# Attention outputs of the second half read from a carried state

## The edit

The state of a unit is the sum, over the 128 tokens of its first half, of slot exponentials times values (64 x 128 for each head). It is made on TensorE ahead of the slot scores, copied by ScalarE, and multiplied with the slot weights of the second half. So the third block of token weights, second-half tokens against first-half tokens, is not computed, nor masked, nor multiplied with the values. The two heads' outputs stand in two banks, the projected output has another bank, and some operations of ScalarE and VectorE change places.

```diff
-        ps_vg, ps_o = ps[:, 2:4, :], ps[:, 2, :]
+        ps_vg = ps[:, 2:4, :]
         ps_aw = ps[:, 4:6, 0:384]
+        ps_state = ps[:, 4, 384:512]
...
-            return 4 if u == LAST else 7
+            return {LAST - 1: 7, LAST: 4}.get(u, 6)
+
+        def o_bank(u, h):
+
+            return 2 if h == 0 else 6 if u == LAST else 7
+
+        def out_tile(u, h, tt):
+            return ps[:, o_bank(u, h), tt * P:(tt + 1) * P]
...
                 def slot_scores(u):
                     b = u % B
                     after(pe, ve_qet, u)
+                    after(pe, ve_acc, u - 1)
                     pe.wait_ge(ac_es, u + 1)
                     pe.wait_ge(ve_at, 2 * u + 2)
                     heads = [slice(h * M, (h + 1) * M) for h in range(2)]
@@ -345,6 +353,18 @@
                         mm = pe.matmul(ps_p[m, P:T], es[:, b % 2, P + h * M:P + (h + 1) * M], at[:, h, T:T + P], start=False, stop=True)
                     mm.then_inc(pe_p, 1)
 
+                def carried_state(u):
+
+                    b = u % B
+                    after(pe, ac_state, u)
+                    pe.wait_ge(ac_es, u + 1)
+                    pe.wait_ge(ve_at, 2 * u + 1)
+                    pe.wait_ge(ac_val, TT * u + 1)
+                    for h in range(2):
+                        m = slice(h * M, (h + 1) * M)
+                        mm = pe.matmul(ps_state[m, :], es[:, b % 2, m], val[:, b % 2, 0, h * DK:(h + 1) * DK], start=True, stop=True)
+                    mm.then_inc(pe_state, 1)
...
                 def token_weights(u):
                     b = u % B
                     pe.wait_ge(ve_qet, u + 1)
+                    pe.wait_ge(ac_state, u + 1)
                     for h in range(2):
                         m = slice(h * M, (h + 1) * M)
                         e = es[m, b % 2, T:2 * T]
-                        pe.matmul(ps_aw[:, h, 0:T], e[:, 0:P], qeT[m, 0:T], start=True, stop=True)
+                        pe.matmul(ps_aw[:, h, 0:P], e[:, 0:P], qeT[m, 0:P], start=True, stop=True)
                         pe.matmul(ps_aw[:, h, T:T + P], e[:, P:T], qeT[m, P:T], start=True, stop=True).then_inc(pe_w2, 1)
 
-                def outputs(u):
-                    b = u % B
-                    pe.wait_ge(ac_val, TT * (u + 1))
+                def carried_outputs(u):
+
                     if u < LAST:
                         pe.wait_ge(ac_val, TT * (u + 1) + 1)
                         pe.wait_ge(ac_th, TT * (u + 1) + 1)
                         pe.wait_ge(ve_gate, TT * (u + 1) + 1)
+                        after(pe, ac_ogh, u)
+                        after(pe, ve_ogl, u)
+                    else:
+                        pe.wait_ge(ve_og, LAST)
+                    for h in range(2):
+                        m = slice(h * M, (h + 1) * M)
+                        pe.matmul(out_tile(u, h, 1), qeT[m, P:T], state[m, :], start=True, stop=False)
+
+                def outputs(u):
+                    b = u % B
+                    pe.wait_ge(ac_val, TT * (u + 1))
                     for h in range(2):
                         pe.wait_ge(ve_wt, 2 * u + h + 1)
                         d = slice(h * DK, (h + 1) * DK)
                         v = val[:, b % 2, :, d]
-                        pe.matmul(ps_o[:, h * P:(h + 1) * P], wt[:, h, 0:P], v[:, 0, :], start=True, stop=True)
-                        pe.matmul(ps_o[:, (2 + h) * P:(3 + h) * P], wt[:, h, P:T], v[:, 0, :], start=True, stop=False)
-                        mm = pe.matmul(ps_o[:, (2 + h) * P:(3 + h) * P], wt[:, h, T:T + P], v[:, 1, :], start=False, stop=True)
+                        pe.matmul(out_tile(u, h, 1), wt[:, h, P:T], v[:, 1, :], start=False, stop=True)
+                        mm = pe.matmul(out_tile(u, h, 0), wt[:, h, 0:P], v[:, 0, :], start=True, stop=True)
...
                     project_q(u + 1)
...
+                    carried_state(u)
                     slot_scores(u)
...
                     token_weights(u)
+                    carried_outputs(u)
                     if u > 0:
                         project_out(u - 1)
...
+                def copy_state(u):
+
+                    act.wait_ge(pe_state, u + 1)
+                    after(act, pe_o, u)
+                    copy(state[:, :], ps_state).then_inc(ac_state, 1)
+
                 def square(u):
                     act.wait_ge(pe_o, u + 1)
                     after(act, ve_ss, u)
-                    act.activation(sq[:, :, 0:DK], ps_o.rearrange("p (a d) -> p a d", a=4), ACT.Square).then_inc(ac_sq, 1)
+                    for h in range(2):
+                        ins = act.activation(sq[:, h::2, 0:DK], ps[:, o_bank(u, h), 0:T].rearrange("p (a d) -> p a d", a=TT), ACT.Square)
+                    ins.then_inc(ac_sq, 1)
...
                         values(u, 1)
+                    copy_state(u)
...
-                    swap_k(u + 1)
                     gate_tanh(u + 1, 0)
                     values(u + 1, 0)
+                    swap_k(u + 1)
                     exp_slots(u + 1)
...
-                        ve.tensor_tensor(wt[:, h, :], ps_aw[:, h, 0:3 * P], mask3, ALU.mult).then_inc(ve_wt, 1)
+                        ve.tensor_tensor(wt[:, h, :].rearrange("p (c t) -> p c t", c=2), diag(ps_aw[:, h, :]), tri2, ALU.mult).then_inc(ve_wt, 1)
...
-                    unread = e if n == 0 else ps_ok
+                    unread = e if n == 0 else ps_k[:, 0:T]
...
-                            out=og[:, g, :], in0=ps_o[:, g * P:(g + 1) * P], scalar=rstd[:, g:g + 1],
+                            out=og[:, g, :], in0=out_tile(u, g % 2, g // 2), scalar=rstd[:, g:g + 1],
...
                     causal_scores(u)
+                    if u > 0:
+                        mean_square(u - 1)
                     if u == 0:
                         low_inner(slice(2 * T, B * T), 2, s1_last)
                     if b == 3 and p + 1 < PAIRS:
                         low_ws2(p + 1)
-                    if u > 1:
-                        accumulate(u - 2)
...
-                    mean_square(u)
+                    if u > 0:
+                        accumulate(u - 1)
+                    if u == LAST - 1:
+                        mean_square(u)
```

More of the change, by code:

```diff
@@ L81, in decoder_layer @@
         tri = con[:, C_TRI:C_TRI + P]
-        mask3 = con[:, C_TRI:C_TRI + 3 * P]
         ident = con[:, C_ID:C_ID + P]
-        ones = con[:, C_TRI + P:C_TRI + 2 * P]
         acc = sb("acc", [P, B * TT, D])
@@ L111, in decoder_layer @@
         at = sb("at", [P, 2, 384])
-        wt = sb("wt", [P, 2, 384])
+        wt = sb("wt", [P, 2, 2 * P])
+        state = sb("state", [P, DK])
         okT = sb("okT", [P, T])
@@ L176, in decoder_layer @@
         s1_cp, s1_last = sem("s1_cp"), sem("s1_last")
[L177 to L180, removed]
+        pe_q, pe_k, pe_s, pe_vg, pe_a, pe_p, pe_okt, pe_qet, pe_w2, pe_o, pe_ogt, pe_wo, pe_state = (
+            sem("pe_" + n) for n in ("q", "k", "s", "vg", "a", "p", "okt", "qet", "w2", "o", "ogt", "wo", "state"))
+        ac_swq, ac_swk, ac_at, ac_ogh, ac_es, ac_exp, ac_val, ac_th, ac_sq, ac_zq, ac_state = (
+            sem("ac_" + n) for n in ("swq", "swk", "at", "ogh", "es", "exp", "val", "th", "sq", "zq", "state"))
         ve_ss, ve_at, ve_og, ve_qcos, ve_kcos, ve_ok, ve_mx, ve_qet, ve_ogl, ve_cum, ve_sc = (
@@ L386, in turn_outputs @@
                     pe.wait_ge(ve_og, u + 1)
-                    after(pe, ve_acc, u)
+                    if u == LAST:
+                        pe.wait_ge(ve_acc, LAST)
                     for g in range(4):
@@ L444, in memory_scores @@
                         pe.wait_ge(ac_swk, UNITS)
+                        pe.wait_ge(ve_cum, UNITS)
                     if b > 0:
@@ L541, in last_step @@
                     memory_scores(0, 0)
+                    carried_state(LAST)
                     slot_scores(LAST)
@@ L548, in last_step @@
                     token_weights(LAST)
+                    carried_outputs(LAST)
                     turn_memory(0, [0])
@@ L800, in last_step @@
                     values(LAST, 1)
+                    copy_state(LAST)
                     outputs_turned(LAST - 1)
@@ L1149, in step @@
                     inverse_sums(u + 1)
-                    mean_square(u)
+                    if u > 0:
+                        accumulate(u - 1)
+                    if u == LAST - 1:
+                        mean_square(u)
                 def last_step():
                     causal_scores(LAST)
-                    accumulate(LAST - 2)
                     gated(LAST - 1)
```

## The computation

```python
A = jnp.where(mask, jnp.einsum('bhtd,bhjd->bhtj', q, k) * scale, 0.0)
ok = enz * jnp.einsum('bhtj,bhjm->bhtm', A, es)
qv = jax.nn.softmax(ok, axis=-1)
W2 = jnp.einsum('bhtm,bhjm->bhtj', qv * enz, es)
W2 = jnp.where(mask, W2, 0.0)                  # causal: j <= t
o = jnp.einsum('bhtj,bhjd->bhtd', W2, v)
o_n = o * jax.lax.rsqrt(jnp.mean(o * o, axis=-1, keepdims=True) + EPS) * g_norm_weight
return (o_n * (g * jax.nn.sigmoid(g))).reshape(B, T, H * DV) @ Wo.T
```

## The kernel as it stood

| | before |
|---|---|
| time, median of 3 runs | 527.63 us (527.12 to 527.88) |
| the profiled execution | 527.01 us |
| its span | 525.2 us |
| TensorE matmul busy | 506.0 us (96%) |
| VectorE busy | 425.9 us (81%) |
| ScalarE busy | 307.8 us (59%) |
| GpSimd busy | 268.5 us (51%) |
| share of TensorE on the chain that ended last | 89% |

### Profiler output for the unedited kernel

One profiled execution on the slowest core, in us unless ns is written; L12 is line 12 of the kernel. 1 busy time (PEld: TensorE's weight loads), 2 busy tenths in 40 slices (PEclk: granted clock), 3 DMA queues, 4 the chain that ended last, 5 costly groups with the idle time before them and its releaser, 6 DMA issues.

```text
span 525.2 us, 10737 instructions
## 1 busy us (share of the span) xinstructions
PE 506.0 (96%) x3602; PEld 442.8 (84%) x3602; DVE 425.9 (81%) x876; ACT 307.8 (59%) x845; POOL 268.5 (51%) x216
## 2 busy tenths in 40 slices
PE   4789999999999999999999999999999999999996
PEld 4678888888888888888888888888888876889895
DVE  3878888898988888888888888888888888767675
ACT  4455756565657565756565666565656564536533
POOL 2455755575548454845484548454845474112011
PEclk9899999999999999999999999999999999999998
DMA  8183020002000200020002000200000020000001
GB/s 293 63 344 162 1 86 2 21 1 86 2 20 1 87 0 21 2 87 1 20 2 86 8 16 7 79 21 3 2 0 2 1 81 1 1 1 22 21 1 40
DMA packets 5733, 22.31 MB, mean 42 GB/s; under 512 B 560, under 2 KB 1840, under 8 KB 4144
## 3 DMA queue, kind: packets, MB, share of 16 engines
q1 hardware_dynamic: 5680, 21.64, 11.5%
HBM read 20.59 MB, written 1.05 MB: 41 GB/s over the span
## 4 chain that ended last, share of the span: by engine, by line
PE 89%; DVE 3%; issue 1%; ACT 1%; POOL 1%; POOLq 0%; DVEq 0%; ACTq 0%
PE ps L278 52%; PE ps L333 5%; PE ps L366 4%; PE ps L343 3%; PE ps L389 3%; PE ps L380 3%; PE ps L381 3%; PE ps L382 3%; PE ps L334 2%; PE ps L450 2%; PE ps L473 2%; PE ps L357 1%; PE ps L367 1%; PE ps L351 1%; PE ps L345 1%
## 5 line engine op out<-in xcount | busy, mean ns | idle before, releaser
L1232 POOL TENSOR_TENSOR rot<-rot,con 128x512 f32<-128x512 f32 x64 | 82.0, 1280 | 73.3 <-ACT rot L593 70.7
L593 ACT ACTIVATE rot<-ps 64x512 f32<-64x512 f32 x128 | 75.9, 593 | 47.1 <-DVE rot L852 45.6
L278 PE MATMUL ps<-xh,wh 128*128 128x256 f32 x256 | 78.8, 308 | 6.6 <-DVE wl L940 6.6
L278 PE MATMUL ps<-xl,wh 128*128 128x256 f32 x256 | 73.0, 285 | 0.0
L278 PE MATMUL ps<-xh,wl 128*128 128x256 f32 x256 | 72.9, 285 | 0.0
L1253 POOL TENSOR_TENSOR rstd<-ss,con 128x4 f32<-128x4 f32 x32 | 32.6, 1018 | 76.9 <-DVE ss L914 76.9
L644 ACT ACTIVATE sq<-ps 128x512 f32<-128x512 f32 x32 | 19.1, 597 | 77.1 <-PE ps L382 77.1
L278 PEld LDWEIGHTS ps<-xh,wh 128*128 128x128 f32 x256 | 49.5, 193 | 11.9 <-DVE xl L965 6.6
L883 DVE RECIPROCAL enzT<-cum 128x256 f32<-128x256 f32 x32 | 56.1, 1753 | 1.1
L278 PE MATMUL ps<-wh,xh 128*128 128x512 f32 x128 | 55.6, 434 | 0.0
L278 PE MATMUL ps<-wh,xl 128*128 128x512 f32 x128 | 50.6, 395 | 0.0
(11 more groups left out here) (142 smaller groups left out, 1464.3 us busy)
## 6 DMA issues: line engine op xcount, KB each, us to landing
wraw<-w_pairs SPq DMA_DIRECT2D x7, 1088.0 KB, 5.1
woraw<-wo_pairs SPq DMA_DIRECT2D x8, 256.0 KB, 2.5
ctxf<-ctx_feat SPq DMA_DIRECT2D x1, 2048.0 KB, 7.6
ctxt<-ctx_tok SPq DMA_DIRECT2D x1, 2048.0 KB, 12.2
acc<-x_tok SPq DMA_DIRECT2D x1, 1024.0 KB, 8.9
w1raw<-w SPq DMA_DIRECT2D x1, 1024.0 KB, 14.1
rot<-w SPq DMA_DIRECT2D x1, 1024.0 KB, 4.8
ctxf<-x_feat SPq DMA_DIRECT2D x1, 768.0 KB, 7.2
```

The costliest lines, as they stand in the source:

```text
L278: mm = pe.matmul(o, a, b, start=first and n == 0, stop=last and n == len(ops) - 1)
L593: return act.activation(o, i, ACT.Copy)
L1232: po.tensor_tensor(heads(dst[:, :]), heads(src[:, :]), sin2, ALU.mult).then_inc(done, 1)
```

## Timing with the edit

| | before | after |
|---|---|---|
| time, median of 10 runs | 527.06 us (526.83 to 527.88) | 528.58 us (528.27 to 528.85) |
| the profiled execution, its span | 527.01 us, 525.2 us | 528.58 us, 526.8 us |

The account below looks back on a forecast made before the run. TensorE was taken to bound the 31 touched steps, 96% busy; 0.64 us removed less 0.44 added gave about 0.2 us a step, 6.4 us over 32 units. Forecast 521.5 us, between 519.3 and 525.0.

Parts of the forecast that it names:

- The matmul sum: TensorE, per step: 0.64 us of matmuls removed from outputs and token weights, 0.44 added by two pairs, about 0.2 saved.
- The rival named there: Heads of the added pairs do not overlap: 0.88 us added against 0.64 removed, about 535 us; slower had chance 0.09.
- the slack of the rotated k: k swap behind a tanh and a copy delays rotated k by up to 0.8 us; 1.17 before the scores should just hold.
- the mean square moves later and the gated outputs become tight: Off TensorE's path: mean square later, gated outputs tight, an earlier accumulate making up for part; no size given.

## Review

### Why the prediction was wrong

**The main cause.** TensorE got its 0.2 us a step, and waited most of it away for the rotated k. The change moved ScalarE's k swap behind a tanh and a copy, so that the tanh, the values and the gate would be done before the new carried outputs overwrite their bank. With three quarters of that swap's columns left out, and nothing else touched, the kernel took 522.96 us instead of 528.58, and from step 2 on the scores followed the outputs at the usual pace. With the whole swap back in its old place that wait was gone as well, but TensorE lost more elsewhere (543.08 us, since the carried outputs then waited behind the gate). The second cause is smaller: the mean square, moved behind the causal mask, holds up GpSimd's inverse root and with it, in every fourth step, the low part of the next value and gate weights. With only these two operations of GpSimd exchanged the kernel took 526.82 us. With both edits it took 521.65 us, and the kernel before, run beside it, 526.8; 521.5 had been forecast for the change. Since three quarters of the swap are left out there, no run shows that a complete kernel reaches this time.

**The matmul sum was right.** The prediction counted 0.64 us removed and 0.44 added, 0.2 us less a step. Without the wait for k, the outputs gave back 0.45 (1.34 to 0.89), the token weights 0.31 (0.20 was expected), the carried outputs cost 0.33 (0.22 was expected) and the state 0.22: a step went from 13.00 to 12.79 us. The two misses of 0.11 are one: the carried outputs now stand last among the matmuls of their shape, and pay for the change of shape that the token weights paid for before. The rival named there, heads that do not overlap, did not happen: the pair for the state adds 0.22 us to the slot scores beside it (0.80 to 1.02), the pace of one 128-wide matmul.

**The step that failed is the slack of the rotated k.** The prediction set a delay of up to 0.8 us, for the k swap behind a tanh and a copy, against 1.17 us between the end of the rotated k and the scores, and let it pass. The delay was well judged: GpSimd's sine product of k started 0.16 us ahead of the token weights before the change (252.95 against 253.11) and 0.52 behind them after it (242.62 against 242.10), 0.68 later. But the slack was read off the old arrival of TensorE. From the token weights to the next scores TensorE needed 3.71 us before (253.11 to 256.82) and needs 3.29 without the wait (0.55 for the token weights, 0.33 for the carried outputs, 1.52 for the output projection, 0.89 for the outputs). The 0.2 us of a step is a net figure: 0.4 is saved just ahead of the scores and 0.2 spent earlier, on the state. So 0.68 + 0.42 + 0.12 for the handoff (GpSimd ended at 245.32, the weight load started at 245.44) is 1.22 us, and 1.17 do not hold it; to the weight load of the scores, which stood 0.10 us ahead of them before, there were only 1.07. The 0.15 us missing are what it cost: a step takes 0.15 us longer with the wait (12.94 against 12.79), of which 0.08 are the wait itself and 0.07 stand in the first score matmul, whose weight load started only 0.03 us ahead of it (245.44 to 245.47). In the steps where ScalarE also splits weights it is 0.08 more.

**The second step that failed** is the sentence that the mean square moves later and the gated outputs become tight. The outputs did hold, but GpSimd's queue was not read on: behind the inverse root stands, in every fourth step, a 2.4 us operation whose result TensorE wants. That the moved mean square made it late is read from the traces (the inverse root waits for it); no run moved it back alone. The weights were done only at 277.92, the projection followed 0.14 us later, and it started 0.60 us after the turn of the outputs instead of 0.36.

**What remains.** The change was measured at 1.5 us slower. In the profiled executions the 29 steps 1 to 29 hold 0.76 us of this, and the stretch ahead of step 1 another 0.85 (35.57 to 36.42). At the end of that stretch stands the longest single wait for the rotated k: its scores start 1.26 us behind the outputs instead of 0.22. Step 0, from the first scores on, took 17.97 us before and 18.20 after. With the k swap shortened it took 17.63 and 17.61, and with it back in its old place 17.41 and 16.76. So here too the late k outweighs what the change saves. The other 0.62 us lie ahead of the first scores (17.60 to 18.22); in the experiments, which all hold the change, they start between 17.80 and 18.39. What the change has to do with that stays open.

**Why the wait was hard to see.** From 51 to 445 us the view of waits gives one wait of 0.2 us for the scores, since the bar of the matmul ahead covers the gap. The Trainium skill says in "Perfetto Trace Analysis", section "Tensor Engine Instruction", that TensorE's end times are estimated and not observed; here the last output's bar ended at 245.55, after the scores had started at 245.47 behind a wait. What tells are the starts: 0.31 us where the pace is 0.22. Ahead of step 1, where the scores came 1.26 us after the outputs, the gap was longer than the bar, and 0.88 us of it are shown.

### What to carry to other kernels

When TensorE's work shrinks, work out each operand's slack again from the new arrival, part by part: a net saving of 0.2 us a step was 0.4 us in the very stretch where the operand had 1.17 us to spare, and the delay of its producer comes on top. Follow every queue that an exchanged operation stands in to its next operation, on all kinds of steps, those that load the next weights above all. On an engine that is always busy, look for waits in the distances of starts, not in idle time.

### What the runs showed of the hardware

A change between matmuls of 128 rows and pairs of 64 rows cost TensorE about 0.2 us: with the carried pair moved between the output projection and the outputs, two more such changes cost 0.40 us a step, and that kernel took 533.18 us. Of this, 0.09 us stood ahead of the pair, 0.20 in it and 0.11 in the first output matmul. The Trainium skill, "TensorEngine Tiling (Array Packing)", section "Key Properties", says that a change of tiling mode drains TensorE; the trace agrees in that time is lost at each change, but does not show by what. Put beside work of its own shape, the pair for the state cost 0.22 us, and the carried outputs 0.33 while the token weights lost 0.31.
